# A state-space product in three fp32r passes, with its operands split in two parts

## The edit

The turned B and the weighted inputs are each held as a high and a low fp32r part, and the state product becomes three fp32r matmuls. GpSimd writes the weighted inputs to `Xf` first, ScalarE copies the high part from it, and GpSimd subtracts for the low part. ScalarE copies the high part of B, VectorE subtracts for the low part. The scan now writes into `M`, the mask product is made in place there, and VectorE first copies the last column of each head to `Le`, which the weighing reads.

```diff
--- before.py
+++ after.py
@@ -456,12 +456,13 @@
         Bc = sb("Bc", [P, L])
         Cc = sb("Cc", [P, 2, L])
         xD = sb("xD", [P, MG, L])
-        Bt = sb("Bt", [P, CH, NS])
+        Bt = two("Bt", [P, CH, NS])
         xdt = sb("xdt", [P, CH, CG])
-        Lm = sb("Lm", [P, 2, HG * P])
         M = sb("M", [P, 2, HG, P])
+        Le = sb("Le", [P, HG])
         CD = sb("CD", [P, 2, HG, P])
-        Xw = sb("Xw", [P, 2, CG])
+        Xf = sb("Xf", [P, CG])
+        Xw = two("Xw", [P, 2, CG])
         S = sb("S", [P, 2, CG])
         St = sb("St", [P, CG])
         y = sb("y", [P, 2, MG, P])
@@ -489,6 +490,7 @@
             "acc", "xc_d", "xD_d", "bt_d", "sg_d", "zh_d", "hi_d"))
         tap, xdt_d, scan, m_d, s_d, y_d, zf_d, zl_d, o_d, var_d, cst, loo_d = (sem(n) for n in (
             "tap", "xdt_d", "scan", "m_d", "s_d", "y_d", "zf_d", "zl_d", "o_d", "var_d", "cst", "loo_d"))
+        le_d, btl_d, xh_d, xl_d = (sem(n) for n in ("le_d", "btl_d", "xh_d", "xl_d"))
         xw_d, cd_d, st_d, sq_d, sum_d, r_d, lo_d, acc_set = (sem(n) for n in (
             "xw_d", "cd_d", "st_d", "sq_d", "sum_d", "r_d", "lo_d", "acc_set"))
         block = ctx.enter_context(nc.Block())
@@ -676,11 +678,11 @@
                 def chunk(j):
 
                     if j < CH - 1:
-                        pe.wait_ge(xw_d, (CH - 1) * s + j + 1)
+                        pe.wait_ge(xl_d, (CH - 1) * s + j + 1)
                         if j == 0:
-                            pe.wait_ge(bt_d, s + 1)
+                            pe.wait_ge(btl_d, s + 1)
                         pe.wait_ge(s_d, (CH - 1) * s + j)
-                        pe.matmul(pss[:], Bt[:, j, :], Xw[:, (b + j) % 2, :], start=True, stop=True).then_inc(ds, 1)
+                        matmul3(pe, pss[:], both(Bt, slice(None), j), both(Xw, slice(None), (b + j) % 2), True, True).then_inc(ds, 1)
                     pe.wait_ge(m_d, CH * s + j + 1)
                     pe.wait_ge(var_d, CH * s + max(j - 1, 0))
                     if j:
@@ -865,19 +867,27 @@
                     for m in range(MG):
                         act.activation(xD[:, m, :], xc[:, m, :], ACT.Copy, scale=dpar[:, m:m + 1]).then_inc(xD_d, 1)
 
+                def high_x(j):
+
+                    act.wait_ge(xw_d, (CH - 1) * s + j + 1)
+                    act.wait_ge(ds, (CH - 1) * s + max(j - 1, 0))
+                    act.activation(Xw[0][:, (b + j) % 2, :], Xf[:], ACT.Copy).then_inc(xh_d, 1)
+
                 def keep_b():
 
                     act.wait_ge(tr, (CH + 1) * (s + 1))
                     act.wait_ge(ds, (CH - 1) * s)
-                    act.activation(Bt[:].rearrange("p c n -> p (c n)"), pt[:, 0, :], ACT.Copy).then_inc(bt_d, 1)
+                    act.activation(Bt[0][:].rearrange("p c n -> p (c n)"), pt[:, 0, :], ACT.Copy).then_inc(bt_d, 1)
 
                 if b == 0:
                     split(O, O + 1)
                 silu_gate(g, b, 1)
                 skip()
+                high_x(0)
                 keep_b()
                 if b == 0:
                     split(O + 2, O + 3)
+                high_x(1)
                 if b == 1:
                     split(X + 4, X + 5)
                 silu_gate(g, b, 2)
@@ -887,6 +897,7 @@
                 squares(0)
                 split(X if b == 0 else GT)
                 finish(0)
+                high_x(2)
                 start(1)
                 split(X + 1 if b == 0 else GT + 1)
                 start(2)
@@ -944,10 +955,16 @@
 
                 s = 2 * g + b
                 dve.wait_ge(ld_daz[j % 2], 16 * (2 * s + j // 2 + 1))
-                dve.wait_ge(m_d, CH * s + max(j - 1, 0))
-                dve.wait_ge(xw_d, (CH - 1) * s + max(j - 1, 0))
-                dve.tensor_tensor_scan(Lm[:, j % 2, :], daz[:, j % 2, :], id8[:].rearrange("p h t -> p (h t)"), 0.0,
+                if j >= 2:
+                    dve.wait_ge(yp, CH * s + j - 1)
+                elif not (isinstance(s, int) and s == 0):
+                    dve.wait_ge(yp, CH * s + j - 1)
+                dve.tensor_tensor_scan(M[:, j % 2].rearrange("p h t -> p (h t)"), daz[:, j % 2, :], id8[:].rearrange("p h t -> p (h t)"), 0.0,
                                        ALU.mult, ALU.add).then_inc(scan, 1)
+                if j < CH - 1:
+                    dve.wait_ge(scan, CH * s + j + 1)
+                    dve.wait_ge(xw_d, (CH - 1) * s + j)
+                    dve.tensor_copy(Le[:].unsqueeze(2), M[:, j % 2, :, P - 1:P]).then_inc(le_d, 1)
 
             for m in range(MC):
                 taps(0, 0, m)
@@ -964,10 +981,16 @@
                     dve.wait_ge(scan, CH * s + j + 1)
                     if j == 0:
                         dve.wait_ge(cb, s + 1)
-                    if j >= 2:
-                        dve.wait_ge(yp, CH * s + j - 1)
-                    dve.tensor_tensor(M[:, j % 2], Lm[:, j % 2, :].rearrange("p (h t) -> p h t", h=HG),
+                    if j < CH - 1:
+                        dve.wait_ge(le_d, (CH - 1) * s + j + 1)
+                    dve.tensor_tensor(M[:, j % 2], M[:, j % 2],
                                       pc[:, j, :].unsqueeze(1).to_broadcast([P, HG, P]), ALU.mult).then_inc(m_d, 1)
+
+                def low_b():
+
+                    dve.wait_ge(bt_d, s + 1)
+                    dve.tensor_tensor(Bt[1][:].rearrange("p c n -> p (c n)"), pt[:, 0, :],
+                                      Bt[0][:].rearrange("p c n -> p (c n)").bitcast(F32), ALU.subtract).then_inc(btl_d, 1)
 
                 def low_out(m):
 
@@ -1026,6 +1049,7 @@
                 x_dt(g, b, 2)
                 decays(g, b, 1)
                 mix(0)
+                low_b()
                 mix(1)
                 x_dt(g, b, 3)
                 state(0)
@@ -1079,12 +1103,18 @@
 
                 def weigh_x(j):
 
-                    pool.wait_ge(scan, CH * s + j + 1)
+                    pool.wait_ge(le_d, (CH - 1) * s + j + 1)
                     pool.wait_ge(xdt_d, CH * s + j + 1)
-                    pool.wait_ge(ds, (CH - 1) * s + (j == 2))
-                    last = Lm[:, j % 2, :].rearrange("p (h t) -> p h t", h=HG)[:, :, P - 1:P].to_broadcast([P, HG, PH])
-                    pool.tensor_tensor(Xw[:, (b + j) % 2, :].rearrange("p (h c) -> p h c", h=HG),
+                    pool.wait_ge(xl_d, (CH - 1) * s + j)
+                    last = Le[:].unsqueeze(2).to_broadcast([P, HG, PH])
+                    pool.tensor_tensor(Xf[:].rearrange("p (h c) -> p h c", h=HG),
                                        xdt[:, j, :].rearrange("p (h c) -> p h c", h=HG), last, ALU.mult).then_inc(xw_d, 1)
+
+                def low_x(j):
+
+                    pool.wait_ge(xh_d, (CH - 1) * s + j + 1)
+                    pool.tensor_tensor(Xw[1][:, (b + j) % 2, :], Xf[:], Xw[0][:, (b + j) % 2, :].bitcast(F32),
+                                       ALU.subtract).then_inc(xl_d, 1)
 
                 def scale_c(j):
 
@@ -1131,14 +1161,19 @@
                 scale_c(1)
                 weigh_x(0)
                 scale_c(2)
+                low_x(0)
                 weigh_x(1)
                 if b == 1:
-                    split(X + 4, X + 5)
+                    split(X + 4)
+                low_x(1)
+                if b == 1:
+                    split(X + 5)
                 decay_state(1)
                 low_z(0)
                 sums(0)
                 weigh_x(2)
                 split(X if b == 0 else GT)
+                low_x(2)
                 split(X + 1 if b == 0 else GT + 1)
                 decay_state(2)
                 root(0)
```

## The program it belongs to

```python
dA = jnp.exp(dt_p * A)
dtx = dt_p[..., None] * x
def step(state, inp):
    dA_t, dtx_t, B_t, C_t = inp
    state = state * dA_t[..., None, None] + dtx_t[..., None] * B_t[:, :, None, :]
    y_t = jnp.einsum('bhpn,bhn->bhp', state, C_t)
    return (state, y_t)
final_state, ys = lax.scan(step, state0, xs)
y = jnp.moveaxis(ys, 0, 1) + x * D[None, None, :, None]
...
out = jnp.einsum('bli,di->bld', yn, out_proj_w)
```

## Where the time went without the edit

| what | value |
|---|---|
| time, median of 3 runs | 1521.8 us (1520.99 to 1525.12) |
| the profiled execution's own time | 1525.71 us |
| its span | 1523.8 us |
| span of the first to the last state product | 87.4 to 899 us |
| busy between 100 and 800 us: TensorE, VectorE, ScalarE, GpSimd | 99.7%, 87.2%, 40.5%, 66.6% |
| granted TensorE clock between 100 and 800 us | 1.00 of full speed |

### Its profile

One profiled execution on the slowest core, in us unless ns is written; L12 is line 12 of the kernel. 1 busy time (PEld: TensorE's weight loads), 2 busy tenths in 40 slices (PEclk: granted clock), 3 DMA queues, 4 the chain that ended last, 5 costly groups with the idle time before them and its releaser, 6 DMA issues. The chain is left out here.

```text
span 1523.8 us, 25189 instructions
## 1 busy us (share of the span) xinstructions
PE 1425.1 (94%) x8344; PEld 1070.8 (70%) x8344; DVE 1140.7 (75%) x1570; ACT 615.1 (40%) x1088; POOL 750.2 (49%) x672
## 2 busy tenths in 40 slices
PE   4799999999999999999999988999989889998898
PEld 3578877877787788788778766777766645545567
DVE  4798898888888978978988866455777556666652
ACT  4344434434434433444434222454433224555541
POOL 3166657567666676666575561322748001222230
PEclk8899999999999999999999998999999979999989
DMA  5233332233233323332323116798447544565222
GB/s 188 84 107 116 91 124 91 97 111 112 86 106 117 103 92 101 124 100 93 117 90 110 59 40 238 279 405 318 126 144 263 140 126 127 156 154 144 75 84 83
DMA packets 89845, 202.79 MB, mean 133 GB/s; under 512 B 13753, under 2 KB 15417, under 8 KB 89513
## 3 DMA queue, kind: packets, MB, share of 16 engines
q1 hardware_dynamic: 86008, 189.50, 38.6%
q0 software_dynamic: 3760, 12.32, 2.5%
HBM read 169.29 MB, written 36.19 MB: 135 GB/s over the span
## 5 line engine op out<-in xcount | busy, mean ns | idle before, releaser
L929 DVE SCALAR_TENSOR_TENSOR ss_cv<-ss_pp,ss_cpar,ss_cv 128x511 f32<-128x511 f32 (+2 forms) x288 | 214.8, 747 | 29.1 <-ACT ss_cv L779 21.7
L949 DVE TENSOR_TENSOR_SCAN ss_Lm<-ss_daz,ss_id 128x1024 f32<-128x1024 f32 x64 | 194.6, 3041 | 0.4
L72 PE MATMUL ss_pp<-xT,wx 128*128 128x512 f32 x384 | 159.2, 415 | 13.4 <-PEq L61 8.5
L73 PE MATMUL ss_pp<-xT,wx 128*128 128x512 f32 x384 | 151.1, 393 | 0.0
L74 PE MATMUL ss_pp<-xT,wx 128*128 128x512 f32 x384 | 150.6, 392 | 0.0
L2605 ACT ACTIVATE fi_PT<-fi_p 128x512 f32<-128x512 f32 x160 | 89.9, 595 | 113.9 <-PE fi_p L2423 113.9
L1097 POOL TENSOR_TENSOR ss_CD<-ss_din,ss_Cc 128x1024 f32<-128x1024 f32 x48 | 122.0, 2542 | 20.6 <-ACT ss_Cc L799 20.6
L1124 POOL TENSOR_TENSOR ss_rstd<-ss_var,ss_half 128x1 f32<-128x1 f32 x64 | 67.5, 1055 | 115.7 <-DVE ss_var L1008 115.1
L1111 POOL TENSOR_TENSOR ss_z<-ss_zf,ss_z 128x512 fp32r<-128x512 f32 x64 | 102.6, 1603 | 28.3 <-ACT ss_z L845 28.3
L72 PE MATMUL ss_pt<-ss_wo,ss_z 128*128 128x512 f32 x256 | 108.0, 422 | 2.3 <-POOL ss_z L1111 2.3
L779 ACT ACTIVATE ss_cv<-ss_pp,ss_cpar 128x512 f32<-128x512 f32 x96 | 74.1, 771 | 85.4 <-PE ss_pp L74 85.4
(11 more groups left out here) (400 smaller groups left out, 3592.6 us busy)
## 6 DMA issues: line engine op xcount, KB each, us to landing
ss_daz<-daz_dram SPq DMA_DIRECT2D x64, 512.0 KB, 3.7
ss_stage<-w_pieces SPq DMA_DIRECT2D x102, 256.0 KB
ss_din<-din_dram SPq DMA_DIRECT2D x48, 512.0 KB, 5.3
mo_raw_gu<-w_gu SPq DMA_DIRECT2D x34, 512.0 KB, 5.4
mo_raw_dn<-w_dn SPq DMA_DIRECT2D x35, 256.0 KB, 7.6
y_dram<-x SPq DMA_DIRECT2D x31, 256.0 KB, 6.7
QK<-q_stack SPq DMA_DIRECT2D x32, 192.0 KB, 4.3
QK<-k_stack SPq DMA_DIRECT2D x32, 192.0 KB, 5.7
```

The lines of the kernel that those rows point to most:

```text
L72: pe.matmul(out, lhs[0], rhs[0], start=start, stop=False)
L73: pe.matmul(out, lhs[0], rhs[1], start=False, stop=False)
L929: dve.scalar_tensor_tensor(cv[:, m % 2, i:], pp[:, m % 2, :L - i], cpar[:, m, KC - 1 - i:KC - i], cv[:, m % 2, i:], ALU.mult, ALU.add).the ...
L949: dve.tensor_tensor_scan(Lm[:, j % 2, :], daz[:, j % 2, :], id8[:].rearrange("p h t -> p (h t)"), 0.0, ALU.mult, ALU.add).then_inc(scan, 1)
```

## Expected

It took TensorE as issue-bound in the state-space stage, VectorE without room in batch 0. Per pair of steps +1.1, -0.3, -0.8 +0.5 and about 0.3 gave near +0.8 us; eight pairs +6, so 1528 us, range 1511 to 1545.

## On the chip

Run time went up by 1.5%.

The changed kernel takes 1545.4 us in the median (1544.94 to 1546.9, 4 runs) beside 1521.4 us for the kernel before on the same chip; the ratio is 1.0154, 95% interval 1.0139 to 1.0168. It is slower by about 24 us. The profiled execution's span went from 1523.8 to 1543.2 us.

A forecast was written before the change was run, and what follows sets the result against it.

The forecast's parts named there:

- The sign and the place: State-space stage, first chunk of a step: no room on the other engines; slower by over 0.3%, chance 0.56.
- a pair of steps: One batch 0 step plus one batch 1 step of the state-space stage: near +0.8 us, eight pairs giving +6 us.
- the stretched scans: VectorE's scans beside GpSimd's new subtractions may be delayed: about 0.3 us for a pair of steps.
- the price of the copy: VectorE, ahead of the first mask product: the small copy takes an estimated 0.2 us with its wait.
- 1.1 us of new VectorE work: VectorE's chain through the taps in batch 0, where TensorE already waits 0.39 us: 1.1 us shows whole.
- The first product's wait: First state product, batch 0: TensorE stalls 0.9 us for B's low part, losing 0.6 net; batch 1 has room on VectorE.
- ScalarE's silu in batch 1: GpSimd's subtractions delay the weighing, ScalarE waits ahead of the gate's silu: about 0.5 us lost against 0.8 won.
- What the three passes save: TensorE state product: 0.95 us falls to about 0.68, saving 0.27 each, 13 us for 48 if nothing else moved.
- The other side: GpSimd's and ScalarE's work fills idle time, VectorE's waits absorb its delay: 1511 us; faster by over 0.3%, chance 0.24.

## Looking back

### Why the prediction was wrong in size and right in direction

The prediction was slower, 1528 us with a range of 1511 to 1545; the measured time is 1545.4 us, 1.0154 of before, just outside. The sign and the place were right; the loss was nearly four times as large as forecast. Against before, a pair of steps was to grow by 0.8 us and grew by 2.68. About half of what was missed lies in batch 0 steps (+1.1 forecast, with the stretched scans counted there; +2.07 measured), half in batch 1 steps (-0.3 forecast, +0.61 measured).

**The main cause of the measured outcome.** In batch 0 steps VectorE, not TensorE, sets the time up to the projection that waits for its taps, and the change puts three things on that chain. From the end of the second scan to the start of the taps the chain took 10.02 us before (405.82 to 415.84) and takes 12.16 us after (414.26 to 426.42), 2.14 us more; a batch 0 step grew by 2.07 us. The end of this chain in the kernel before, third scan to taps:

```profile
410.88 2.28 DVE L949 TENSOR_TENSOR_SCAN ss_Lm<-ss_daz,ss_id 128x1024 f32<-128x1024 f32 x1
413.08 2.84 DVE L976 SCALAR_TENSOR_TENSOR ss_wo<-ss_stage,ss_npar,ss_wo 128x512 fp32r<-128x512 f32 x2
415.84 2.31 DVE L929 SCALAR_TENSOR_TENSOR ss_cv<-ss_pp,ss_cpar,ss_cv 128x511 f32<-128x511 f32 x3
```

The parts of the 2.14 us: the copy of the last column behind the second scan and what it sets back, 1.10 us; the low part of B, 0.60 us; the copy behind the third scan, 0.42 us net of what the operation behind it no longer loses. The largest on this chain is the tiny copy. Moving it to ScalarE, with everything computed, took the kernel from 1.0154 to 1.0044 of the kernel before, about 17 of the 24 us by the medians and 13.6 us in the traces. The copy on VectorE by itself, with the mask product in place and the old fp32 product, made the kernel 1.0054 of before.

Over the whole stage the low parts weigh about as much as the copy. From its first to its last product of C and B the stage took 798.2 us before and 819.9 in the changed kernel; it took 806.3 with the copy moved to ScalarE, 806.9 with both low parts left out, and 795.0 with both at once. Either one taken away gives 13 to 14 us, so neither is the cause alone: added to the 795.0, the copy on VectorE costs 11.9 us, the low parts 11.3, and the two together 24.9. The last 1.7 us come only when both are there.

**The step that failed: the price of the copy.** The forecast put 1.1 us of new VectorE work on the batch 0 chain, and in it 0.2 us for each copy of the last column with its wait; the chain grew by 2.14 us. Measured, the copy takes 0.17 us when nothing is beside it and costs 0.5 us on the chain; and in the changed kernel its median is 0.98 us: behind the second scan it stands behind GpSimd's new subtraction, which was held by the scan and goes ahead of it, and behind the third behind one that was there before. With the new subtractions left out the copy behind the second scan fell to 0.17 us and the one behind the third stayed at 1.07. The prediction named scans stretched by GpSimd and put 0.3 us for a pair of steps on it. It looked at the long operation: the mean scan even fell, from 3062 to 2848 ns between 200 and 800 us, and the short operation behind it and the gating product of y (869 to 1325 ns) were held instead. Leaving out GpSimd's subtractions alone took the changed kernel from 1545.4 to 1534.1 us.

**The first product's wait.** The prediction said that TensorE would stand 0.9 us for B's low part in batch 0, a net loss of 0.6, and that batch 1 would have room on VectorE. In batch 0 the place was right, the size was not: the gap ahead of the product was 1.94 us in place of 0.22, because from the scan's end to the mask product the copy took 1.03 us, 0.8 more than assumed. For batch 1 the step failed outright. There the same chain ended at 471.74 us, and TensorE, which would have been there at 471.03, started at 471.84: 0.8 us lost on the side that was thought to have room. Changed kernel, VectorE and TensorE in a batch 1 step:

```profile
471.06 0.68 DVE L992 TENSOR_TENSOR ss_Bt<-ss_pt,ss_Bt 128x512 fp32r<-128x512 f32 x1
...
471.84 0.47 PE L72 MATMUL ss_ps<-ss_Xw,ss_Bt 128*128 128x512 f32 x1 [0.65 <-issue]
```

**ScalarE's silu in batch 1.** The prediction charged 0.5 us to a gate's silu that comes late, as GpSimd's subtractions hold up the weighing and that holds up ScalarE. This is real but hidden: with B's low part left out TensorE waited 0.68 us there for the silu, and batch 1 steps were no shorter (53.34 us); with the copy on ScalarE it waited 0.58 us; with GpSimd's subtractions left out it did not wait for it and a batch 1 step was 52.56 us. In the changed kernel the longer wait ahead of the product covers it.

**What the three passes save.** The prediction counted 0.27 us a product. From the product's start to the next matmul it is 0.95 us before and 0.79 after (421.97 to 422.76), so 0.16 us, or at most 7.7 us for 48; the first product of a step, which comes after a wait, takes 0.87 (417.20 to 418.07) and saves only 0.08. The changed kernel's second product:

```profile
421.97 0.40 PE L72 MATMUL ss_ps<-ss_Xw,ss_Bt 128*128 128x512 f32 x1
...
422.76 0.45 PE L695 MATMUL ss_py<-ss_M,ss_xdt 128*64 128x128 f32 x4
```

Three passes at 0.23 us do take 0.69, but the matmul that follows then starts 0.32 us after the last fp32r pass. That row was there to be read: the fourth chunk of the kernel before, which has no state product, shows the same 0.32 us:

```profile
488.06 0.39 PE L74 MATMUL ss_pp<-xT,wx 128*128 128x512 f32 x1
488.38 0.45 PE L693 MATMUL ss_py<-ss_M,ss_xdt 128*64 128x128 f32 x4
```

The wide fp32 product of the kernel before, by contrast, started 0.22 us after the fp32r matmul ahead of it (406.81 and 407.03). Why the small fp32 matmul starts later is not shown. The Trainium skill, in "FP8 and Floating Point Precision", section "TensorE Precision Notes", states that true fp32 is four passes through the array; the 0.95 us agree, being close to four times 0.23.

**The other side.** The prediction's strongest way to a faster kernel was that the new work would fall into idle time. With both low parts left out and the copy on ScalarE the kernel is faster, 0.9978 (0.9963 to 0.9994), about 3 us and not 13: even then batch 0 steps are set by VectorE and gain 0.07 us. That kernel lacks work which the product needs; of those that do all of it, the best, with the copy on ScalarE, is still slower than before, 1.0044 (1.0027 to 1.0060).

What stays open: in batch 1 the wait of 0.81 us less what the three products save in the trace (0.08, 0.16 and 0.15 us) gives +0.42 us, and a step grew by 0.61. The other 0.2 us are spread over the rest of the step, at most 0.05 us in one run of like matmuls, with no wait shown; their cause was not found.

### What to carry to other kernels

Before work is taken from a busy TensorE, look at each wait in its row, however short: a wait of 0.4 us for VectorE already said that VectorE set the time of that stretch, and there a microsecond saved on TensorE was worth next to nothing and one added on VectorE counted whole. A tiny copy between a long scan and its consumer is not priced by its length: it costs the gaps at both ends (0.5 us for 0.17 here), and where GpSimd has an operation pending it can cost that one too (1.03 us here); another engine may do it at a steady price, as ScalarE did here at 0.20 to 0.22 us. And when two additions share a chain, test them apart and together: here taking away either gave 13 to 14 us of a loss of 21.7. Price a matmul by the distance to the next one in the place where it will stand.

### What the runs showed of the hardware

- A GpSimd operation that has been held by a VectorE scan went ahead of the VectorE copy queued behind that scan: the 128x8 copy took 0.98 us with a subtraction pending that takes 1.28 us by itself, and 0.17 us without it.
- A VectorE operation with one input in PSUM was not held in the same place: the mask product took 1.19 us, starting at once behind the scan, with the GpSimd subtraction still running.
- Done by ScalarE, the same 128x8 copy took 0.20 to 0.22 us in all of 48 cases, beside the same GpSimd work.
- The first small fp32 matmul of a chunk starts 0.32 us after the last fp32r matmul, where fp32r matmuls follow each other at 0.23 us; so three fp32r passes were worth 0.16 us against one fp32 matmul, and not 0.27.
